# Attention on integer codes in two halves of the PE array, with all row sums on TensorE

## The edit

Both operands are now used as integer codes. For the maxima, the codes of q (exact in bf16) are multiplied with the three parts of k: 48 rows, 0 to 47. For the scores, three parts of q are multiplied with k's codes, and six rows more carry the maximum times the inverse of k's scale: 54 rows, 64 to 117. The scale of k is applied by the exp instruction. The row sums of all eight steps are matmuls on TensorE; the pair additions on GpSimd and VectorE are gone. GpSimd splits the maxima, ScalarE copies them. The division by the row sum moves from the attention to the start of each token block, with the inverse sums read from DRAM. The projection stores one more part of q, and for k it stores the codes three times and six rows of inverse scales (15 stores a turn in place of 3). In a step the four score matmuls are issued first, then the four max matmuls, then sums and products.

```diff
-Q_PART = (0, 0, 1, 0, 2, 1)
-K_PART = (0, 1, 0, 2, 0, 1)
-SROWS = len(Q_PART) * HD
-MROWS = SROWS + SPLITS
+PARTS = SPLITS + 1
+R_PART = (0, 1, 2, 0, 1, 0)
+N_PART = (0, 0, 0, 1, 1, 2)
+MAX_ROWS = SPLITS * HD
+SUM_BASE = 64
+SUM_ROWS = SPLITS * HD + len(R_PART)
...
 def project(...):
...
             def store(i):
-                for s in range(SPLITS):
+                for s in range(PARTS if is_q else SPLITS):
+                    sp.dma_start(dst_t[s, :, :, chunk].rearrange("f p n -> p f n"), parts_t[:, s, :, :]).then_inc(stored, 16)
+                if not is_q:
+                    for k in range(KB):
+                        for n in range(SPLITS):
+                            sp.dma_start(sum_dram[k * H // KB:(k + 1) * H // KB, n * HD:(n + 1) * HD, chunk], parts_t[:, SPLITS, k, :]).then_inc(stored, 16)
+                    for n, s in enumerate(R_PART):
+                        sp.dma_start(sum_dram[:, SPLITS * HD + n, chunk], inv_t[s * H:(s + 1) * H, :]).then_inc(stored, 16)
...
 def attention(...):
...
+            def bank_free(h, c, o, qb, kh):
+                pe.wait_ge(a_reduced, (unit(h, c) * NOCT + o) * (QB * 2) + last_in_bank(qb * 2 + kh) + 1 + BANKS)
+            def maxima(h, c, o, qb, kh):
+                b = qb * 2 + kh
+                pe.matmul(ps_a[b % BANKS][:, :], q_op[0:MAX_ROWS, c, qb * P:(qb + 1) * P],
+                          k_max[:, h % 2, bass.ds(o * (OCT * P) + kh * 512, 512)], start=True, stop=True).then_inc(a_ready, 1)
+            def scores(h, c, o, j, half, part):
+                s = (unit(h, c) * NOCT + o) * OCT + j
+                if part == 0:
+                    pe.wait_ge(exp_done, 2 * (s - 1) + half + 1 + HALVES)
+                n = half * 2 + part
+                mm = pe.matmul(ps_s[:, half, part * 512:(part + 1) * 512], k_sum[SR, j // GRP, j % GRP * P:(j % GRP + 1) * P],
+                               q_op[SR, c, n * 512:(n + 1) * 512], start=True, stop=True)
...
                 for j in range(OCT):
-                    if w is not None:
-                        maxima(w, o, 2 * j, 0)
-                    if u is not None:
-                        scores(u, o, j, 0)
...
+                    for i in range(4):
+                        scores(hs, c, o, j, i // 2, i % 2)
+                    for i in range(4):
+                        if hm is not None:
+                            bank_free(hm, c, o, 2 * j + i // 2, i % 2)
+                            pe.sem_inc(passed["pe"], 1)
+                            maxima(hm, c, o, 2 * j + i // 2, i % 2)
...
+                    if not first:
+                        sums(n if j else n - 1, (j - 1) % OCT)
+                        pv(n if j >= 2 else n - 1, (j - 2) % OCT, False, False)
...
-                        act.activation(y[:, j, half * (QC // 2):(half + 1) * (QC // 2)], ps_s[:, half, :], ACT.Exp).then_inc(exp_done, 1)
+                        act.activation(y[:, j, half * (QC // 2):(half + 1) * (QC // 2)], ps_s[:, half, :], ACT.Exp,
+                                       scale=scale[:, j // GRP, j % GRP:j % GRP + 1]).then_inc(exp_done, 1)
...
-                        pool.tensor_tensor(y[:, two, piece], y[:, two, piece], y[:, one, piece], ALU.add).then_inc(y_paired["B"], 1)
...
-                vec.tensor_tensor(y[:, two, piece], y[:, two, piece], y[:, one, piece], ALU.add).then_inc(y_paired["A"], 1)
...
 def token_blocks(...):
...
             with vec.Fori(0, turns) as i:
-                vec.wait_ge(in_done, (i + 1) * 32)
+                vec.wait_ge(in_done, (i + 1) * 64)
+                for f in range(KB):
+                    vec.scalar_tensor_tensor(at[:, f, :], at[:, f, :], v_scale[:, f:f + 1], rz[:, f, :], ALU.mult, ALU.mult).then_inc(V.sem, V.step(f"at{f}"))
...
             with pe.Fori(0, turns) as i:
-                pe.wait_ge(in_done, (i + 1) * 32)
-                pe.wait_ge(V.sem, V.before(f"y{TT - 1}", i))
+                pe.wait_ge(V.sem, V.at("at1", i))
                 by_token(at, wp, PA, rows[:, 0:C]).then_inc(M.sem, M.step("wp"))
```

More of the change, by code:

```diff
@@ L183, in _ @@
                 store(i)
-            sp.wait_ge(stored, turns * SPLITS * 16 + 16)
+            sp.wait_ge(stored, turns * STORES * 16 + 16)
+        @block.gpsimd
+        def _(pool):
+            pool.sem_inc(G.sem, G.turn_len)
+            with pool.Fori(0, turns) as i:
+                pool.wait_ge(V2.sem, V2.at("scale", i))
+                pool.sem_inc(passed[1], 1)
+                pool.tensor_copy(scales[:, :, bass.ds(i * NT, NT)], scale[:, :, :].rearrange("p (t h) a -> p h (t a)", t=NT)).then_inc(G.sem, 1)
+                if not is_q:
+                    pool.wait_ge(G.sem, G.before("inv2", i))
+                    pool.wait_ge(V2.sem, V2.at("rscale", i))
+                    pool.sem_inc(passed[1], 1)
+                    pool.tensor_scalar(neg[:, :, :], rscale[:, :, :].rearrange("p (t h) a -> p t (h a)", t=NT), -1.0, 1.0, ALU.mult, ALU.mult).then_inc(G.sem, 1)
+                    pool.wait_ge(T2.sem, T2.before("parts_t", i))
+                    for s in range(SPLITS):
+                        pool.wait_ge(G.sem, G.at(("neg", "rest1", "rest2")[s], i))
+                        pool.sem_inc(passed[1], 1)
+                        pool.tensor_copy(inv[:, :, s, :], neg[:, :, :]).then_inc(G.sem, 1)
+                        if s < SPLITS - 1:
+                            pool.wait_ge(G.sem, G.at(f"inv{s}", i))
+                            pool.tensor_tensor(neg[:, :, :], neg[:, :, :], inv[:, :, s, :], ALU.subtract).then_inc(G.sem, 1)
         @block.vector
@@ L225, in stage2 @@
                 vec.wait_ge(V2.sem, V2.at("scale", i))
+                if not is_q:
+                    vec.wait_ge(G.sem, G.before("neg", i))
                 vec.reciprocal(rscale[:, :, :], scale[:, :, :]).then_inc(V2.sem, 1)
@@ L320, in stage2 @@
             def stage2(i):
+                if not is_q:
+                    pe.wait_ge(G.sem, G.at("inv2", i))
                 pe.wait_ge(A2.sem, A2.at("part2", i))
-                for s in range(SPLITS):
+                for s in range(PARTS):
                     for t in range(NT):
@@ L325, in stage2 @@
                             mm = pe.transpose(ps_p[:, s, k, t * P:(t + 1) * P], parts[:, s, t * H + k * H // KB:t * H + (k + 1) * H // KB, :].rearrange("p h d -> p (h d)"), ident_b[:, :])
+                if not is_q:
+                    for t in range(NT):
+                        mm = pe.transpose(ps_i[0:SPLITS * H, 0, t * P:(t + 1) * P], inv[:, t, :, :].rearrange("p s h -> p (s h)"), ident_b[:, :])
                 mm.then_inc(T2.sem, 1)
@@ L397, in _, with attention @@
             mm.then_inc(spread, 1)
[L399 to L416, removed]
+def attention(nc, q_dram, k_dram, sum_dram, v_int, q_scale, k_scale, attn_T, z_dram, ident_b):
     QB = QC // P
@@ L483, in a_pairs @@
[L483 to L500, removed]
-            octet(0, NC_, 0, True)
-            with eng.Fori(0, UNITS - NC_ - 1) as u:
-                with eng.Fori(1, NOCT) as o:
-                    octet(u, u + NC_, o, False)
-                octet(u + 1, u + (NC_ + 1), 0, True)
-            for u in range(UNITS - NC_ - 1, UNITS):
+        z_done, pv_done, group_done = sem("z_done"), sem("pv_done"), sem("group_done")
@@ new lines, in attention, with unit, is_int, start @@
+        m_found, m_step, n_turned, n_copied = sem("m_found"), sem("m_step"), sem("n_turned"), sem("n_copied")
+        pv_copied = sem("pv_copied")
+        passed = {n: sem(f"passed_{n}") for n in ("pe", "pool", "sp")}
+        M_STEPS = 2 * SPLITS
+        block = ctx.enter_context(nc.Block())
+        def unit(h, c):
+            return h * NC_ + c
+        def is_int(h, n):
+            return isinstance(h, int) and h == n
+        def start(h, c):
+            return is_int(h, 0) and c == 0
@@ new lines, in after, with last, over @@
+        def after(h, c):
+            return (h, c + 1) if c + 1 < NC_ else (h + 1, 0)
+        def last(h, c):
+            return is_int(h, H - 1) and c == NC_ - 1
+        def over(eng, octet):
+            for c in range(NC_):
+                octet(0, 1, c, 0, True)
+                with eng.Fori(1, NOCT) as o:
+                    octet(0, 1, c, o, False)
+            with eng.Fori(1, H - 1) as h:
+                for c in range(NC_):
+                    octet(h, h + 1, c, 0, True)
+                    with eng.Fori(1, NOCT) as o:
+                        octet(h, h + 1, c, o, False)
+            for c in range(NC_):
+                octet(H - 1, None, c, 0, True)
@@ L546, in sums, with pv @@
+            def sums(oct_no, j):
+                pe.wait_ge(exp_done, 2 * (oct_no * OCT + j) + 2 + HALVES)
                 for n in range(SUB):
-                    mm = pe.matmul(ps_o[32 * n:32 * n + VT, :], ones_z[:, :], y[:, slot, n * 512:(n + 1) * 512], start=False, stop=False)
+                    mm = pe.matmul(ps_o[32 * n:32 * n + VT, :], ones_z[:, :], y[:, j, n * 512:(n + 1) * 512], start=False, stop=False)
```

(208 more changed lines are left out.)

451 lines of the change are left out of this document (137 added, 314 removed).

## The computation

```python
q = (x @ Wq + bq).reshape(1, B * N, H, hd)
kv = (cond @ Wkv + bkv).reshape(1, -1, 2, H, hd)
q, k = _fq_sym(q * scale, axis=-1), _fq_sym(k, axis=-1)   # codes -127..127 times a scale per row and head
v = _fq_sym(v, axis=2)
attn = jnp.einsum('bhqd,bhkd->bhqk', q, k)
attn = jax.nn.softmax(attn.astype(jnp.float32), axis=-1)
attn = _fq_unsigned(attn, axis=-1)                        # codes 0..255, scale from the row's maximum
out = jnp.einsum('bhqk,bhkd->bhqd', attn, v)
...
x = x + out @ Wp + bp
```

## Where the time went without the edit

| | |
|---|---|
| time, median of 3 runs | 9090.38 us (9073.36 to 9117.72) |
| span of the profiled execution | 9132.3 us |
| TensorE matmul busy | 8090.3 us (89%) |
| VectorE busy | 6970.9 us (76%) |
| GpSimd busy | 5263.0 us (58%) |
| ScalarE busy | 4627.8 us (51%) |
| stretch 3000 to 4000 us: PE, DVE, ACT, POOL busy | 978.44, 905.59, 606.14, 811.41 us |
| the same stretch: granted TensorE clock | 0.99 of full |
| stretch 250 to 500 us (projection of k): PE, DVE, ACT busy; clock | 218.44, 90.95, 91.53 us; 0.64 |

### Its profile

How to read it: one execution, slowest core, us unless ns; L and a number is a source line. 1 busy time by engine, 2 the same in 40 slices (tenths; PEclk the granted TensorE clock), 3 DMA queues, 4 the chain that set the end, 5 groups by cost and what they waited for, 6 DMA issues and landing times. The chain is left out here.

```text
span 9132.3 us, 170769 instructions
## 1 busy us (share of the span) xinstructions
PE 8090.3 (89%) x42564; PEld 2620.6 (29%) x42564; DVE 6970.9 (76%) x11031; ACT 4627.8 (51%) x4922; POOL 5263.0 (58%) x3025
## 2 busy tenths in 40 slices
PE   6874999999999999999999999999999986666666
PEld 3320122222222222222222222222222212233333
DVE  4348989989998998989898988989898943333333
ACT  3330056666666565656565655666565664322322
POOL 0000087888888887878887877888887874000000
PEclk6665599999999999999999999999999987776777
DMA  1110000000000000000000000000000001000000
GB/s 50 46 45 10 11 4 12 5 10 7 9 9 7 11 7 12 5 11 7 9 8 8 11 7 12 5 11 7 9 8 8 3 4 36 7 7 14 7 7 5
DMA packets 448667, 108.02 MB, mean 12 GB/s; under 512 B 365335, under 2 KB 427419, under 8 KB 448412
## 3 DMA queue, kind: packets, MB, share of 16 engines
q1 hardware_dynamic: 448636, 107.64, 5.8%
HBM read 65.17 MB, written 27.26 MB: 10 GB/s over the span
## 5 line engine op out<-in xcount | busy, mean ns | idle before, releaser
L778 DVE TENSOR_REDUCE mx<-ps_a 128x512 f32 (+1 forms) x8192 | 5169.5, 684 | 604.3 <-PE ps_a L568 581.7
L659 ACT ACTIVATE y<-ps_s 128x1024 f32<-128x1024 f32 x4096 | 3977.2, 1021 | 2902.7 <-PE ps_s L528 2850.9
L689 POOL TENSOR_SCALAR p_int<-y 128x2048 f16<-128x2048 f32 x2048 | 4043.5, 1974 | 1557.0 <-ACT y L659 1401.0
L568 PE MATMUL ps_a<-k_op,q_op 96*128 (+1 forms) x8192 | 3277.1, 401 | 263.4 <-DMA q_op<-q_split 127.6
L528 PE MATMUL ps_s<-q_op,k_op 99*128 (+1 forms) x8192 | 2553.7, 385 | 49.4 <-ACT y L659 37.5
L547 PE MATMUL ps_o<-y,ones_z 128*32 128x512 f32 x12544 | 1698.2, 616 | 33.4 <-DVE y L754 33.4
L568 PEld LDWEIGHTS ps_a<-k_op,q_op 96*128 (+1 forms) x8192 | 792.0, 97 | 2838.4 <-DVE mx L778 1512.5
L696 POOL TENSOR_TENSOR y<-y 128x512 f32<-128x512 f32 x960 | 1216.6, 1267 | 77.5
L528 PEld LDWEIGHTS ps_s<-q_op,k_op 99*128 (+1 forms) x8192 | 760.0, 98 | 908.0 <-issue 203.8
L556 PE MATMUL ps_o<-p_int,v_tile 128*32 128x512 f16 x8192 | 820.6, 393 | 0.0
L754 DVE TENSOR_TENSOR y<-y 128x672 f32<-128x672 f32 (+1 forms) x672 | 690.4, 1029 | 93.6 <-POOL p_int L689 93.6
(11 more groups left out here) (234 smaller groups left out, 3328.8 us busy)
## 6 DMA issues: line engine op xcount, KB each, us to landing
k_op<-k_split SPq DMA_DIRECT2D x720, 32.0 KB, 1.7
k_split<-k_parts_t SPq DMA_DIRECT2D x96, 128.0 KB, 1.8
q_op<-q_split SPq DMA_DIRECT2D x192, 64.0 KB, 2.2
v_tile<-v_int SPq DMA_DIRECT2D x512, 20.0 KB, 2.1
k_x<-ctx SPq DMA_DIRECT2D x32, 256.0 KB, 2.8
q_split<-q_parts_t SPq DMA_DIRECT2D x48, 128.0 KB, 1.8
q_x<-x SPq DMA_DIRECT2D x16, 256.0 KB, 2.8
z_sb<-pv_sb SPq DMA_DIRECT2D x128, 32.0 KB, 2.0
```

What stands on the lines that cost most here:

```text
L568: pe.matmul(ps_a[b % BANKS][:, :], q_op[0:SROWS, q_of(w), qb * P:(qb + 1) * P], k_op[0:SROWS, k_of(w), bass.ds(o * (OCT * P) + kh * 512, 5 ...
L659: act.activation(y[:, j, half * (QC // 2):(half + 1) * (QC // 2)], ps_s[:, half, :], ACT.Exp).then_inc(exp_done, 1)
L689: pool.tensor_scalar(p_int[:, j % 4, :], y[:, j, :], HALF, 1.0, ALU.add, ALU.mult).then_inc(rounded, 1)
L778: vec.tensor_reduce(mx[:, qb, bass.ds(o * 2 + kh, 1)], ps_a[(qb * 2 + kh) % BANKS][:, :], AX.X, ALU.max).then_inc(a_reduced, 1)
```

## Expected

It took TensorE as the limit, with the loop through three banks deciding: 0.40 us more over 1920 steps (770 us), about 35 us in the last head, about 85 us elsewhere; 9980 us predicted, range 9720 to 10330.

## Measured

Slower: a run takes 11.7% more time than it did.

The changed kernel takes 10145.33 us (median of 4 runs, 10130.17 to 10150.05) against 9081.87 us for the kernel before on the same chip: a ratio of 1.117, 95% interval 1.114 to 1.120. The profiled execution has a span of 10148.3 us against 9132.3 us, 1016 us more.

The account below looks back on a forecast made before the run.

Parts of the forecast that it names:

- The direction and the main cause: Whole kernel: slower (chance 0.86), because the fourth max matmul needs the first one's bank and everything behind it on TensorE waits.
- The step of 3.56 us, or 3.78 us without overlap: Step with maxima: 3.56 us if the first max matmul overlaps the fourth score, 3.78 if not; 3.62 us taken.
- From the first max matmul to the fourth: Loop through three banks: 0.53 us to the reduction, 0.66 us reduction, about 0.1 us signalling; 1.32 us claimed.
- The 0.31 us from the fourth max matmul to the sums: TensorE in each step: 0.31 us until the row sums start, from 1.20 less four matmuls at 0.22.
- VectorE's idle time before reductions: Before the change, 3000 to 6000 us: VectorE's maximum reductions idle for only about 0.3 us of a 3.22 us step.
- at most one pair of matmuls: Row halves of TensorE: issued four and four, only one score and max matmul at the border can overlap.
- The other way it could go: Steps with maxima: halves overlap and reductions keep ahead, step falls to TensorE's floor of 2.95 us, near 8700 us; faster 0.10.
- The average step: Steps with maxima: from 3.22 to 3.62 us, 0.40 us more over 1920 steps, 770 us.
- The last head: Last head, without maxima: gets full row sums, about 35 us more.
- Projections and token blocks: More stored pieces for k and two more VectorE operations in series at token-block starts: about 85 us together, an estimate.
- The two extra row sums: TensorE: eight row sums per octet of steps in place of six; a step's sums take 0.88 us in series.

## Looking back

### Why the prediction came out near the measured time

**The direction and the main cause: right, and shown.** The prediction said that the fourth max matmul of a step waits until the first one's bank has been reduced, that everything behind it on TensorE waits with it, and that the step therefore grows though TensorE has less to do. The changed kernel's trace has TensorE idle for 785 us out of 3000 ahead of max matmuls, ended by VectorE; with scores and maxima issued in turn it is 286 us. Issuing scores and maxima in turn, with all else as in the changed kernel, took 8850.36 us against 10145.33 us. That one choice of order costs 1295 us; the rest of the change is then 2.6% faster than the kernel before (ratio 0.974). So the order is the main cause of the slowdown. Making the first bank's reduction 0.21 us longer made each step 0.19 us longer. Reducing the second bank twice, which is 0.62 us more work for VectorE in each step but work that no matmul of the same step waits for, added only 141 us to the whole kernel.

**The step of 3.56 us, or 3.78 us without overlap: the size right, one reason wrong.** A steady step took 3.57 us, or 3.62 us with its share of the correction for the rounding offset. Two of its terms had slips. From the first max matmul to the fourth the prediction wrote 1.32 us, though its own terms, 0.53 + 0.66 + 0.1, add to 1.29; from the fourth score, where it let the first max matmul start, the trace has 1.39 us. The 0.31 us from the fourth max matmul to the sums came true (0.30), but not by the working given: 1.20 less four matmuls at 0.22 is 0.32 and counts from the end of the fourth, in a step whose scores were held up (four in 1.27 us in place of 1.04). A step of the last head without that (scores at 7408.29, sums at 7409.26) gives 0.97 less 0.66, which is 0.31 us. VectorE's idle time before reductions is 218.6 us over 932 steps, 0.23 us and not 0.3; nothing hangs on it.

The larger fault is in the reason. The prediction held that at most one pair of matmuls, the fourth score and the first maximum, could overlap, as they are issued four and four. In the trace three max matmuls have starts 0.01 us behind the first three scores. Their completion signals came only behind the fourth score's, 0.035, 0.069 and 0.103 us after it, so VectorE could not start sooner than if only that one pair had overlapped. So a wrong idea of the array gave the right time, and that was luck: in this trace the signals leave in program order, which the prediction did not reckon with. With scores and maxima in turn the same work, hardly moved in the array, lets VectorE start 0.54 us behind the first max matmul in place of 1.20 us.

**The other way it could go: named, but for the wrong reason.** The prediction gave, as the strongest case against itself, a step at TensorE's floor of 2.95 us, without a working for that figure, ending near 8700 us. The changed kernel did not go that way. With scores and maxima issued in turn the steady step was 2.95 us with the correction (2.89 without) and the time 8850.36 us; but that is no floor, since TensorE still waited 0.34 us in each such step for the first bank.

**The average step: too small.** 0.40 us over 1920 steps is 770 us; the stretch between the first and the last unit's maxima grew by 994 us. The prediction compared two different things: 3.22 us is the average step before, with what the start of each unit costs in it, and 3.62 us is a steady step after, without. By the starts of the first score of each octet, mean of 29 units:

| octets of a unit, us | first | second | third to seventh, each | eighth | unit |
|---|---|---|---|---|---|
| before | 29.7 | 26.6 | 24.6 | 26.3 | 205.8 |
| after | 34.5 | 29.0 | 29.0 | 30.5 | 238.9 |

A steady step grew from 3.08 us (24.64 / 8) to 3.62 us (28.97 / 8), so by 0.54 us and not 0.40. Eight steady octets after are 231.8 us; the 7.1 us that are missing to 238.9, over 30 units 214 us, are what the prediction left out. They are not a new cost: before, the start of a unit cost 8.7 us (205.8 less 197.1). TensorE's granted clock in the first octets fell from 0.96 to 0.79 on average, yet the start of a unit did not become dearer in sum. The whole growth lies in the steady steps.

**The last head: wrong way.** Full row sums were to cost 35 us there. The last head got 52 us shorter, 318.8 us against 371.0 us. The sum had looked at TensorE's work alone. Before, without max matmuls beside them, the pair additions held TensorE up: between 7320 and 7660 us VectorE waited 192 us for GpSimd's rounding in front of them, TensorE waited 31 us for VectorE's additions (13 waits) and 23 us for exp, and its granted clock was 0.89. The change takes these additions away and runs that head at 0.98. This is read from the two traces, not isolated by a run.

**Projections and token blocks: right in sum.** 85 us were estimated and 49 + 25 = 74 us measured.

**The two extra row sums: the size held.** The prediction put a sum at 0.88 us in series, 0.22 us a step. With two more sums in each octet the kernel took 10593.23 us in one run, 448 us more, or 0.22 us over each of 2048 steps. Their price is under half of the loss, and with scores and maxima in turn the kernel is faster than before in spite of it.

In sum the terms missed in both directions, and part of it cancelled: the average step by 224 us too little (994 against 770), the last head by 87 us too much, projections and token blocks by 11 us too much. 9980 us were predicted and 10145 us measured. The remaining 40 us come from the medians, which lie further apart (1063 us) than the profiled executions (1016 us).

### What to carry to other kernels

When matmuls are put into two halves of the array, issue them in turn: here that took 8850 us against 10145 us for four and four. Both halves ran at once in either order, but a signal left only behind those of the matmuls issued ahead of it. It follows that the matmul whose result another engine waits for should be issued first of its pair; no run here tried that.

An engine that works in program order turns a wait in the middle of its step into a wait for everything behind it. Before grouping work, ask for each instruction that waits which event releases it, and lay the time from that event's cause along the step; the busy time (here 826 us less) says nothing about it.

In a loop of this kind, lengthening one instruction a little on the suspected path, and the same kind of work beside the path, separates the two quickly; a large lengthening may change the clock and hide the size.

### What the runs showed of the hardware

- Max matmuls on rows 0 to 47 had starts 0.01 us behind scores on rows 64 to 117, the first of them ahead of three scores that the program issues before it; their signals came in program order, 0.035 us apart.
- With the max matmuls contracting all 128 rows, a matmul of 54 rows and one of 128 rows in turn are 0.32 us apart, two of the same shape 0.22 us.
- With the first bank reduced twice, the wait of TensorE grew from 1.02 to about 1.6 us a step, and the granted clock fell from 0.97 to 0.61: 0.62 us of extra work in a step became 2.1 us (3000 us over 514 roundings are 5.84 us, against 3.745).
- The exp instruction on 128x1024 took 1111 ns with its scale read from a tile and 1021 ns without, 90 ns more on each of 4096; no run changed the scale alone. It lay beside the path here: between 3000 and 6000 us the score matmuls of the changed kernel waited 5.3 us in all for exp.
